# A transformer block with routed experts: four of twelve shared-expert steps moved behind the expert tiles, with new order of scatters, loads and first projections

## The edit

- Steps 8 to 11 of the shared expert, the last four of the second half of the tokens (batches 2 and 3), run behind the tiles. Their weights and `hT` of the two batches are loaded again (and `hT` is first kept in DRAM), and split in tiles 38 to 43.
- The result of the first eight steps is scaled by ScalarE and written into the third sum in DRAM ahead of the tiles' adds. The late part is added to `x` at the very end.
- Six of the weight pieces that were split beside the shared steps are split beside the tiles: one in each of the tiles 0 to 13, ScalarE one tile ahead.
- For the last batch, norm, logits and routing are put earlier in the engines' orders; the counts come from the choice of the last batch itself; its rows are scattered by rank, and the loads of tiles 0 to 3 each wait for their rank alone.
- The first projections use unsplit fp32 operands, `x` of batches 1 to 3 is loaded later, and its statistics move into the first batch.

```diff
+LATE = 4
...
-        IN_ATTENTION, IN_SHARED = 3, 9
+        IN_ATTENTION, IN_SHARED = 3, 3
...
-        IN_TILE = (0, 1, 2, 4, 5, 6, 8, 9)
-        LOAD_AFTER = (2, 2, 2, 2) + tuple(t + 5 for t in IN_TILE[:-RAW])
+        OVER_SHARED = LAST_AT + 6
+        IN_TILE = tuple(range(14))
+        LOADED_EARLY = 1
+        LOAD_AFTER = (3, 3, 3) + tuple(t + 6 for t in IN_TILE[:-RAW])
...
+        SHARED_IN_SUM = SUMS - 1
+
+        def sums_of(s, b):
+            return sums_d[s][b * SEQ:(b + 1) * SEQ, :].rearrange("(p t) n -> p t n", t=NT)
...
+        EARLY = STEPS - LATE
+        LATE_BATCHES = (2, 3)
+        DEAD = 4
+        LATE_LOADS = (38, 39, 40)
+        LATE_SPLITS = (38, 39, 40, 41, 42, 43)
+        LATE_PARTS = LATE + 2
...
-            sp.dma_start(xs[:, 1:BATCH], x_v[:, 1:BATCH]).then_inc(in_x_rest, 16)
...
+            sp.dma_start(xs[:, 1:BATCH], x_v[:, 1:BATCH]).then_inc(in_x_rest, 16)
             sp.dma_start(gw_raw[:, :, :], gate_d.rearrange("(c p) n -> p c n", p=P)).then_inc(in_gw, 16)
+            sp.wait_ge(k_ok, 1)
+            sp.wait_ge(q_ok, 2)
...
+            for j in range(LOADED_EARLY):
+                load_expert_piece(LAST_AT + j)
             sp.wait_ge(table_ok, 1)
-            for i in range(2):
-                sp.wait_ge(rows_sent[i], 16 * TOP_K * TOKEN_TILES // 2)
+            sp.wait_ge(rows_sent[0], 16 * TOP_K * NT * 2)
+            sp.wait_ge(rows_sent[1], 16 * TOP_K * NT)
             with sp.register("row_of_tile") as reg:
                 for t in range(TILES):
                     sp.reg_load(reg, table[0:1, 1, t:t + 1])
                     if t >= X_RING:
                         sp.wait_ge(xt_ok, t - X_RING + 1)
                         sp.wait_ge(x_read, t - X_RING + 1)
+                    if t < TOP_K:
+                        sp.wait_ge(last_rows_sent[t], 16 * NT)
                     start = sp.snap(reg, min_val=0, max_val=(BLOCKS - 1) * P)
                     sp.dma_start(x_of_tile[:, t % X_RING, :], x_rows[bass.ds(start, P), :]).then_inc(x_in[t % X_RING], 16)
-                    for j, after in enumerate(LOAD_AFTER):
+                    for j, after in enumerate(LOAD_AFTER, LOADED_EARLY):
                         if after == t:
                             load_expert_piece(LAST_AT + j)
+                    if t == X_RING - 1:
+                        for b in range(BATCH):
+                            sp.wait_ge(fin_ok, b + 1)
+                            sp.wait_ge(sums_zero, 16 * SUMS)
+                            sp.dma_start(sums_of(SHARED_IN_SUM, b), shared_add[:, b % 2]).then_inc(shared_in[b % 2], 16)
+                    if t == LATE_LOADS[0]:
+                        wait_split(sp, PIECES - 1)
+                        sp.wait_ge(yt_ok, 8 * DEAD)
+                        sp.wait_ge(h_saved, 32)
+                        for n in range(LATE):
+                            sp.dma_start(late_raw(n), up_d[SHARED_ORDER[SHARED_CHUNKS - LATE + n]]).then_inc(late_in[n], 16)
+                    if t == LATE_LOADS[1]:
+                        for n in range(2):
+                            sp.dma_start(late_raw(LATE + n), h_rows[n]).then_inc(late_in[LATE + n], 16)
+                    if t == LATE_LOADS[2]:
+                        for n in range(LATE):
+                            sp.dma_start(sdn_late[:, n, :], down_d[SHARED_ORDER[SHARED_CHUNKS - LATE + n]]).then_inc(sdn_late_in, 16)
 
             for s in range(SUMS):
                 sp.wait_ge(sum_in[s], 16 * ((TILES - s + SUMS - 1) // SUMS))
-            for b in (0, 3, 1, 2):
+            for half in range(2):
                 for s in range(SUMS):
-                    sp.dma_start(summed[:, s, b], sums_d[s][b * SEQ:(b + 1) * SEQ, :].rearrange("(t p) n -> p t n", p=P)).then_inc(summed_in[b], 16)
-            for b in range(BATCH):
-                if b < BATCH - 1:
-                    sp.wait_ge(x2_ok, b + 1)
-                else:
-                    sp.wait_ge(x2_of_last, 1)
+                    sp.dma_start(summed[:, s, 2 * half:2 * half + 2],
+                                 sums_d[s][half * HALF:(half + 1) * HALF, :].rearrange("(b p t) n -> p b t n", p=P, t=NT)).then_inc(summed_in[half], 16)
+            sp.wait_ge(x2_ok, 1)
+            sp.dma_start(out_v[:, 1], xs[:, 1]).then_inc(out_ok, 16)
+            sp.wait_ge(x2_by_pool, 1)
+            sp.dma_start(out_v[:, 0], xs[:, 0]).then_inc(out_ok, 16)
+            for b in (2, 3):
+                sp.wait_ge(x2_ok, b)
                 sp.dma_start(out_v[:, b], xs[:, b]).then_inc(out_ok, 16)
             sp.wait_ge(out_ok, 16 * BATCH)
...
+            def first_k():
+
+                pe.wait_ge(h_ok, 1)
+                pe.wait_ge(raw_in[0], 16)
+                for c in range(KC):
+                    mm = nc.tensor.matmul(misc[:, 0:SEQ], raw_piece(0)[:, c, 0:HD], hbuf[:, c, :], start=(c == 0), stop=(c == KC - 1))
+                mm.then_inc(k_ok, 1)
+
+            def first_q(p):
+
+                if p == 0:
+                    pe.wait_ge(raw_in[1], 16)
+                else:
+                    pe.wait_ge(q_cos, p)
+                for j in range(2):
+                    for c in range(KC):
+                        mm = nc.tensor.matmul(q_ps[:, j, :], raw_piece(1)[:, c, (2 * p + j) * HD:(2 * p + j + 1) * HD], hbuf[:, c, :],
+                                              start=(j == 0 and c == 0), stop=(c == KC - 1), skip_group_check=True)
+                mm.then_inc(q_ok, 1)
 
...
-            def totals():
-                pe.wait_ge(so_far_ok, BATCH + 1)
-                pe.wait_ge(rank_out, BATCH)
-                nc.tensor.matmul(count_ps, ones_bf[:, :], so_far[:, :], start=True, stop=True).then_inc(count_ok, 1)
+            def totals(b):
+
+                nc.tensor.matmul(count_ps, ones_bf[:, :], so_far[:, :], start=True, stop=False, skip_group_check=True)
+                for t in range(NT):
+                    mm = nc.tensor.matmul(count_ps, ones_bf[:, :], chosen[:, t, :], start=False, stop=(t == NT - 1), skip_group_check=True)
+                mm.then_inc(count_ok, 1)
...
+                if s == EARLY and i == 0:
+                    pe.wait_ge(act_ok, TILES)
+                    pe.wait_ge(late_lo, LATE_PARTS)
...
+            first_k()
+            first_q(0)
             pe.wait_ge(h_lo, 1)
             wait_split(pe, K_SPLIT)
-            project_k(0, 0)
-            wait_split(pe, Q_SPLIT[0])
-            project_q(0, 0)
             pe.wait_ge(k_cos, 1)
             project_k(0, 1)
-            project_q(0, 1)
-            pe.wait_ge(in_mod_rest, 16)
-            modulation(1, (3, 4), 0)
+            first_q(1)
             scores(0, 0)
             wait_split(pe, Q_SPLIT[1])
             project_q(0, 2)
+            pe.wait_ge(in_mod_rest, 16)
...
-            down(1)
             pe.wait_ge(rank_out, b)
             norm_transposes(norm2(b))
+            down(1)
             gate_or_up(3, 0)
+            router_logits(b)
+            rows_back(b, bank[3])
+            logit_transposes(b)
             gate_or_up(3, 1)
-            router_logits(b)
             down(2)
-            rows_back(b, bank[3])
+            pe.wait_ge(rexp_ok, BATCH)
+            ranks(b)
+            totals(b)
             gate_or_up(4, 0)
-            logit_transposes(b)
             gate_or_up(4, 1)
             down(3)
+            table_transposes()
             gate_or_up(5, 0)
             down(4)
             pe.wait_ge(y_read, BATCH)
             gate_or_up(6, 0)
             gate_or_up(6, 1)
             down(5)
-            pe.wait_ge(rexp_ok, BATCH)
-            ranks(b)
             gate_or_up(7, 0)
             gate_or_up(7, 1)
             down(6)
-            gate_or_up(8, 0)
-            totals()
-            gate_or_up(8, 1)
-            down(7)
-            gate_or_up(9, 0)
-            table_transposes()
-            gate_or_up(9, 1)
-            down(8)
-            gate_or_up(10, 0)
-            gate_or_up(10, 1)
-            down(9)
-            gate_or_up(11, 0)
-            down(10)
             x_transposes(0)
             x_transposes(1)
-            down(11)
...
+                gate_or_up(8, 0)
+                gate_or_up(8, 1)
                 expert_down(TILES - 1, expert_of[TILES - 1])
+                gate_or_up(9, 0)
+                gate_or_up(9, 1)
+                down(8)
+                gate_or_up(10, 0)
+                gate_or_up(10, 1)
+                down(9)
+                gate_or_up(11, 0)
+                down(10)
+                down(11)
...
+            def late_split_hi(j):
+                act.wait_ge(late_in[j], 16)
+                (hi, _), of = late_hi_lo(j)
+                nc.scalar.activation(hi, of, ACT.Copy).then_inc(late_hi, 1)
+
+            def shared_out(b):
+
+                act.wait_ge(down_ok, STEPS // 2 if b < 2 else EARLY)
+                act.wait_ge(chosen_ok, BATCH)
+                if b >= 2:
+                    act.wait_ge(shared_in[b % 2], 16)
+                for t in range(NT):
```

(147 more changed lines are left out.)

149 lines of the change are left out of this document (73 added, 76 removed).

## The program it belongs to

```python
x = x + ga * attn(layernorm(x) * (1 + ca) + sa, Wq, Wk, Wv, Wo)
h = layernorm(x) * (1 + cb) + sb
shared = (silu(h @ sg_w.T) * (h @ su_w.T)) @ sdown.T * sigmoid(h @ sgate_w.T)
topk_w, topk_ids = top_k(softmax(h @ gate_w.T), 4)
for e in range(16):
    coef = sum(where(topk_ids == e, topk_w, 0), -1)
    acc += (silu(h @ w1[e].T) * (h @ w3[e].T)) @ w2[e].T * coef
x = x + gb * (shared + acc)
```

## The kernel as it stood

| | |
|---|---|
| time, median of 3 (lowest, highest) | 477.51 us (475.65, 478.21) |
| the profiled execution | 476.24 us |
| its span | 474.4 us |
| TensorE matmul busy | 409.5 us (86%) |
| VectorE busy | 305.8 us (64%) |
| GpSimd busy | 300.1 us (63%) |
| ScalarE busy | 269.5 us (57%) |

### Profiler output for the unedited kernel

One profiled execution on the slowest core, in us unless ns is written; L12 is line 12 of the kernel. 1 busy time (PEld: TensorE's weight loads), 2 busy tenths in 40 slices (PEclk: granted clock), 3 DMA queues, 4 the chain that ended last, 5 costly groups with the idle time before them and its releaser, 6 DMA issues. The chain is left out here.

```text
span 474.4 us, 9095 instructions
## 1 busy us (share of the span) xinstructions
PE 409.5 (86%) x2555; PEld 363.2 (77%) x2555; DVE 305.8 (64%) x1040; ACT 269.5 (57%) x759; POOL 300.1 (63%) x248
## 2 busy tenths in 40 slices
PE   3598799999988888999999999999788999999600
PEld 3596698889977676987878888878577999999500
DVE  4646675457857877766877644669776666666326
ACT  3356658768576546676557752642577555655300
POOL 2485677668756448886868973565355677777713
PEclk9899999999999999999999999999999999999955
DMA  8941089999910001000000332265687787886583
GB/s 250 375 166 31 1 280 345 341 338 339 340 63 24 0 23 35 14 24 26 25 1 25 110 104 89 90 205 162 164 196 131 128 131 129 135 125 110 68 241 124
DMA packets 55448, 65.30 MB, mean 138 GB/s; under 512 B 3560, under 2 KB 48744, under 8 KB 55400
## 3 DMA queue, kind: packets, MB, share of 16 engines
q1 hardware_dynamic: 47096, 54.04, 37.8%
q0 software_dynamic: 8304, 10.69, 14.1%
HBM read 29.09 MB, written 35.62 MB: 136 GB/s over the span
## 5 line engine op out<-in xcount | busy, mean ns | idle before, releaser
L1700 POOL DMA_INDIRECT sums<-out_of,ids x47 | 73.4, 1561 | 36.8 <-ACT out_of L1086 30.6
L1665 POOL TENSOR_TENSOR probs<-probs,rsum 128x768 f32<-128x768 f32 x32 | 47.0, 1470 | 66.0 <-DVE rsum L1224 65.9
L654 PE MATMUL bank<-w_all,xT 128*128 x282 | 56.8, 337 | 4.8 <-DVE xT L1421 3.7
L557 PE MATMUL bank<-wo,oT 128*128 128x256 f32 x256 | 60.8, 380 | 0.0
L481 PE MATMUL bank<-hT,wq 128*128 128x256 f32 x384 | 54.5, 293 | 0.1
L481 PEld LDWEIGHTS bank<-hT,wq 128*128 128x128 f32 x384 | 49.7, 196 | 1.6 <-DVE work L1198 0.8
L557 PEld LDWEIGHTS bank<-wo,oT 128*128 128x128 f32 x256 | 46.6, 190 | 5.5
L654 PEld LDWEIGHTS bank<-w_all,xT 128*128 128x128 f32 x282 | 44.2, 188 | 7.5 <-issue 7.4
L678 PE MATMUL bank<-w_all,aT 88*128 x282 | 45.2, 296 | 0.0
L1643 POOL TENSOR_TENSOR work<-work,sinT 128x512 f32<-128x512 f32 x32 | 44.4, 1388 | 0.0
L1648 POOL TENSOR_TENSOR qT<-work 128x512 f32<-128x512 f32 x32 | 42.6, 1332 | 2.5
(11 more groups left out here) (196 smaller groups left out, 967.8 us busy)
## 6 DMA issues: line engine op xcount, KB each, us to landing
x_rows<-blank SPq DMA_DIRECT2D x4, 4968.0 KB, 36.5
x_of_tile<-x_rows SPq DMA_DIRECT2D x47, 138.0 KB, 2.9
raw<-gate_up_dram SPq DMA_DIRECT2D x10, 512.0 KB
sums<-blank SPq DMA_DIRECT2D x3, 1152.0 KB, 8.0
summed<-sums SPq DMA_DIRECT2D x12, 256.0 KB, 5.3
raw<-down_dram SPq DMA_DIRECT2D x8, 352.0 KB
raw<-wq_dram SPq DMA_DIRECT2D x4, 512.0 KB
wo<-wo_dram SPq DMA_DIRECT2D x4, 512.0 KB, 9.9
```

The costliest lines, as they stand in the source:

```text
L557: mm = nc.tensor.matmul(y_ps[:, t, :], oT[:, j, t * P:(t + 1) * P], wo[:, 2 * p + j, :], start=(p == 0 and j == 0 and t == 0), stop=(p == ...
L654: mm = nc.tensor.matmul(gu_ps[t % 2], xT[:, t % 2, xsel, kc, :], w_gu[:, e, ws, kc, :, :].rearrange("p e g n -> p (e g) n"), start=(k == 0 ...
L1665: nc.gpsimd.tensor_tensor(e, e, by, ALU.mult).then_inc(norm_ok, 1)
L1700: nc.gpsimd.indirect_dma_start(sums_d[t % SUMS][:, :], bass.IndirectOffsetOnAxis(ids[:, t % IDS:t % IDS + 1], 0), out_of[:, t % 4, :], Non ...
```

## Timing with the edit

New time over old: 1.0088, so slower.

| | before | after |
|---|---|---|
| time, median (lowest, highest) | 476.58 us (475.43, 478.21) | 481.03 us (479.10, 481.90) |
| the profiled execution, its span | 476.24, 474.4 us | 479.10, 477.3 us |

Each is the median of four runs. The ratio is 1.0088, with a 95% interval of 1.0044 to 1.0131: the change made the kernel slower by 0.9%, clear of the noise. The profiled execution of the change is the fastest of its four, so the leads read from the two traces are some 1.6 us kinder to it than the medians.

A forecast was written before the change was run, and what follows sets the result against it. It took TensorE as the limit between attention and the tiles; 13.5 - 5.5 (pieces and late splits) + 3 (start) - 0.5 (unnamed) gave 10.5 us less, 467 us, range 460 to 474.

The forecast's parts named there:

- tail: Behind the tiles, 27.6 us without TensorE work: counted as unchanged within 1.5 us, with the late steps running beside the sums' arrival.
- an allowance of 3 us in tiles 0 to 3: Taken off the earlier tile start for waits on scatters, writes of the shared result and pieces loaded together.
- transition to the tiles: Between attention and tiles: moving four steps starts tiles up to 17 us earlier; 13 to 14 us gained after 3 us off.
- start: At the kernel's start: unsplit projections and later statistics give some 3 us of TensorE's 3.06 us wait for the first rope product.
- weight pieces in the tiles: In the tiles: six more pieces at about 1.1 us would cost 6.7 us; counted as 5 us, ScalarE a tile ahead.
- late splits: Splits of the weights loaded again for the moved steps: counted as 0.5 us more.
- The strongest other side: In 14 tiles, waits for weights at 3.6 us each, tail 5 us longer: about 480 us; chance of slower 0.05.

## Afterwards

### Why the prediction was wrong

**The main cause.** The prediction was 467 us, 10.5 us less; the kernel took 481.03, 0.9% more (ratio 1.0088, 1.0044 to 1.0131). The lead it counted on was there: in the profiled executions the first tile started 13.6 us earlier. What gave it back, or kept it from being larger, is the order in which the change queues the work: weight pieces are split one tile before they are used, 2 MB of late loads go out at once, the last shared product stands behind a batch of sums, VectorE's routing runs beside a split on GpSimd, and ScalarE waits for a write that is queued behind weight loads. With five such places reordered, and no work removed, the same change ran at a ratio of 0.9807 (0.9756 to 0.9858), 466.79 us. That is 2.8%, about 13.4 us, below the change as made, and 10.7 us below the kernel before it (477.53 us), the size that was forecast. Reordering alone therefore decides the sign. That the size matches is in part luck: with the five places reordered the lead at the first tile is 18.9 us, where the forecast's terms add up to 16.5, and the tail costs 3.4 us, where they have 0.5. And how much of it comes from the moved steps stays open, since the reordered kernel with the steps put back was not run.

**The step that failed.** The prediction added up prices of work and put the waits between the engines' queues at nothing, but for an allowance of 3 us in tiles 0 to 3. Its terms, and what the two profiled executions show in their place: transition to the tiles, less that allowance, +13.5 and +11.4; start +3 and +1.7; weight pieces in the tiles -5 and -7.0; late splits -0.5 and -4.3; tail -0.5 (the last term of the sum, which it doesn't name) and -4.7. That is +10.5 forecast and -2.9 measured. Late splits and tail make up 8.0 of the 13.4 us between them.

**"A gain of 13 to 14 us" at the transition from the shared expert to the tiles, after 3 us off for tiles 0 to 3.** The lead at tile 0 was 13.6 us, of which 1.7 us came from the start of the kernel, so the transition gave 11.9, and tiles 0 to 2 then took another 0.5. (The six traces with the change's code up to there have the first tile at 323.1 to 326.7 us; 323.09 is the earliest.) The mechanism was right and the size 2 us too large; what was missed is a stall of TensorE of 3.64 us in the middle of the shared steps. There a small product of the routing on VectorE took 3.08 us beside GpSimd's split of a weight piece. With that split moved to VectorE the product took 0.19 us, the stall fell to 0.79 us and tile 0 started 5.7 us earlier. It is also part of why putting the four steps back did not bring the old time back (ratio 1.0099, 1.0065 to 1.0133): that kernel has the same stall, 3.65 us, and a wait of ScalarE of 6.77 us for the write of the shared result. Both belong to the new order, not to the steps that were moved.

**"The tiles pay 5 us" for the six weight pieces that are now split beside them.** Tiles 2 to 16 paid 7.0 us (43.26 us against 36.31). The prediction priced a piece at 1.1 us of extra work; what set the pace is a loop in which TensorE waits for the split, and VectorE waits for TensorE before it makes the next one. With the split ahead of the wait the same tiles took 40.2 us. That ScalarE's running a tile ahead saves some, as the step has it, isn't shown: with the steps back in place tiles 3 to 16 took 29.75 us against 34.17 before the change, but tiles 0 to 16 took 42.6 against 42.0.

**"0.5 us for the late splits."** The stretch from tile 16 to the last tile cost 4.3 us, and its loads cost more than its splits: in the profile two tiles were 4.34 us apart where 2.12 is the pace, with VectorE waiting 3.42 us for an indirect add. With the loads spread over ten tiles the hole was gone (2.1 us a tile) and the stretch cost 1.1 us more than before the change. In the whole time this alone showed 0.2%, within the interval.

**"The tail as unchanged, within 1.5 us."** This step failed most: from the last tile's gate and up matmuls to the end it was 36.7 us, 32.0 before. The first moved step stands ahead of the last tile's down matmuls and delays the last add by some 2.5 us (the last tile's result left the matmul's output 4.5 us after those matmuls without it, 6.99 with it), and the sums on VectorE take 15.9 us instead of 13.2. Running the last shared product ahead of the sums took 5.4 us off TensorE's wait and 1.1 us off the tail: not TensorE but VectorE ends it. The three traces with that edit have tails of 35.4 to 35.6 us, the five that keep the change's tail (the change itself among them) 36.7 to 38.4. Even with the five reorderings the tail was 35.4 us; these 3.4 us more than before were not recovered by any run here.

**"Some 3 us" at the start** were 1.7 at the end of attention. TensorE's wait of 3.06 us for the first rope product became one of 1.30 us for VectorE and one of 0.84 for GpSimd behind it.

**The strongest other side** that the prediction named, tiles that wait for weights at 3.6 us each and a tail longer by 5 us, with 480 us, is close to what happened: tiles 8 to 15 took 3.5 us each and the tail grew by 4.7. The chance of 0.90 for a faster kernel was too high: the rows were read as prices and not as waits.

**What hides what.** Singly, the five edits gave ratios of 1.0103 (last product first), 1.0008 (weight splits ahead of the tile's product), 1.0067 (late loads spread), 1.0074 (GpSimd's split on VectorE) and 1.0032 (shared result written early) in place of 1.0088, each with an interval of 0.4 to 0.5% to either side. The split on VectorE brings tile 0 forward by 5.7 us and leaves 0.5 us at tile 16, since ScalarE's wait for the write grows from 3.02 to 6.48 us. The early write wins 1.7 us by tile 2, and they too are gone at tile 16. On top of the other three, the split on VectorE and the early write together took the ratio from 0.9944 to 0.9807, 1.4%; their single effects add up to 0.7%. What each is worth for itself remains open; that they decide the sign together was measured.

### What to carry to other kernels

When work is moved off the critical path, look up in each in-order engine queue what now stands directly ahead of the next thing that the path waits for; as the tiles' loop here shows, a piece made one step before its use can turn a throughput cost into a loop of waits. Judge a lead at several events along the trace and not only at its end, for a lead that is lost again says where. And try such fixes together as well as singly: one wait less often lengthens the next.

### What was unexpected of the hardware

VectorE's product of two 128x32 operands took 3.08 us beside a split on GpSimd, and 0.19 us where GpSimd ran only scatters. In the tail two of its 128x512 operations took 1.63 and 1.64 us beside GpSimd's, where others took 0.69. The Trainium skill says, in "SBUF — State Buffer", section "Who interferes with whom", that a VectorE instruction with two inputs in SBUF contends with a GpSimd instruction that reads SBUF, and that this contention is an exclusive lock. The trace agrees on the blocking: the product ended at 301.58 us, 0.06 after the split. The same section says that the order of issue decides who blocks; the records don't show that order, for the product is recorded from 298.50 us and the split, which it waited out, from 299.15. In the tail this lengthens VectorE's sums; no run here took it away, so what it costs there isn't shown.

TensorE came back from its longer waits at a lower clock. From the table by stages of the kernel after (stretch, its length, busy times of TensorE, its weight loads, VectorE, ScalarE and GpSimd, granted clock, DMA share, GB/s):

```profile
466.00:470.00 4.00, 3.72 (x8) 2.49 (x8) 2.58 (x3) 0.00 (x0) 0.00 (x0) 0.50 0.26 88
```

Behind 6.68 us of standing, the last eight down matmuls ran at 0.50, that is 1.2 of 2.4 GHz, in 3.78 us; in the kernel with five reorderings, behind a wait of 0.28 us, they ran at 1.00 and took 1.99. Six gate and up matmuls of the shared expert ran at 0.50 behind the stall of 3.64 us and took 2.90 us; at 1.00, behind a wait of 0.79, they took 1.63. A wait was thus paid a second time in the matmuls behind it.
